# Two-layer fused transformer block: a weight load moved behind a stack load, four score banks in one tile, and one matmul group in another PSUM bank

**Trace summary.** One profiled execution on the slowest core, in us unless ns is written; L12 is line 12 of the kernel. 1 busy time (PEld: TensorE's weight loads), 2 busy tenths in 40 slices (PEclk: granted clock), 3 DMA queues, 4 the chain that ended last, 5 costly groups with the idle time before them and its releaser, 6 DMA issues.

```text
span 915.0 us, 17960 instructions
## 1 busy us (share of the span) xinstructions
PE 753.5 (82%) x6360; PEld 437.8 (48%) x6360; DVE 645.9 (71%) x1537; ACT 517.8 (57%) x1095; POOL 378.9 (41%) x612
## 2 busy tenths in 40 slices
PE   1956898878988988897898985888878978798996
PEld 1743655454545544335565752444434434255664
DVE  8874676848677686753876678689888788866443
ACT  2556456646575764563454654666777666554554
POOL 7314023444653542233453662314333432264654
PEclk9979689989999998779998997889999798768999
DMA  9004333141240403000000174145415532000111
GB/s 261 4 1 90 52 113 76 31 92 38 39 76 2 76 22 55 2 2 1 1 1 1 42 115 115 42 64 86 68 34 82 74 65 26 1 2 16 30 30 45
DMA packets 64857, 45.12 MB, mean 49 GB/s; under 512 B 9600, under 2 KB 63456, under 8 KB 64768
## 3 DMA queue, kind: packets, MB, share of 16 engines
q1 hardware_dynamic: 64768, 43.97, 24.3%
HBM read 30.34 MB, written 13.43 MB: 48 GB/s over the span
## 4 chain that ended last, share of the span: by engine, by line
PE 35%; DVE 19%; issue 18%; ACT 7%; POOL 7%; SPq 3%; DMA 3%; POOLq 0%; DVEq 0%; ACTq 0%
PE bank L902 5%; PE bank L1407 4%; POOL r L1709 4%; PE bank L887 4%; DVE pr L1082 4%; PE bank L867 3%; PE bank L813 3%; SPq L1165 3%; PE bank L923 3%; DVE rden L1093 2%; DMA ks<-bounce 2%; PE bank L847 2%; PE bank L249 2%; PE bank L1422 2%; DVE nd L1090 2%
## 5 line engine op out<-in xcount | busy, mean ns | idle before, releaser
L887 PE MATMUL bank<-qs,ks 114*128 114x328 f16 (+1 forms) x512 | 155.8, 333 | 23.9 <-ACT pr L978 11.2
L1056 DVE TENSOR_REDUCE mx<-bank 82x3 f32<-82x492 f32 (+1 forms) x192 | 112.6, 601 | 54.7 <-PE bank L847 54.2
L902 PE MATMUL bank<-pr,vp 82*32 82x164 f32 x2048 | 138.8, 348 | 11.3 <-ACT pr L981 11.1
L978 ACT ACTIVATE pr<-bank 82x328 f32<-82x328 f32 x256 | 107.7, 437 | 70.2 <-PE bank L887 67.3
L1082 DVE TENSOR_SCALAR pr<-bank 82x328 f32<-82x328 f32 x256 | 114.1, 483 | 25.0 <-PE bank L887 24.5
L1137 POOL TENSOR_TENSOR ol<-on,oh 128x164 f16<-128x164 f32 x64 | 32.1, 502 | 221.6 <-ACT oh L1015 221.6
L981 ACT ACTIVATE pr<-pr 82x1312 f32<-82x1312 f32 x64 | 82.9, 1296 | 38.7 <-DVE pr L1082 38.6
L847 PE MATMUL bank<-ks,qs 112*128 112x164 f16 x512 | 73.6, 254 | 23.3 <-DVE mx L1056 15.4
L887 PEld LDWEIGHTS bank<-qs,ks 114*128 114x128 f16 (+1 forms) x512 | 48.5, 102 | 81.3 <-DVE pr L1082 25.8
L902 PEld LDWEIGHTS bank<-pr,vp 82*32 82x32 f32 x2048 | 43.1, 114 | 85.1 <-issue 54.3
L1093 DVE RECIPROCAL rden<-nd 128x164 f32<-128x164 f32 x64 | 75.4, 1178 | 2.2
(11 more groups left out here) (227 smaller groups left out, 1626.8 us busy)
## 6 DMA issues: line engine op xcount, KB each, us to landing
qs<-bounce SPq DMA_DIRECT2D x112, 82.0 KB, 3.3
ks<-bounce SPq DMA_DIRECT2D x112, 82.0 KB, 4.0
bounce<-qkh SPq DMA_DIRECT2D x32, 164.0 KB, 2.4
bounce<-qkl SPq DMA_DIRECT2D x32, 164.0 KB, 2.9
out<-r SPq DMA_DIRECT2D x8, 320.0 KB
r<-in_txt SPq DMA_DIRECT2D x4, 512.0 KB, 10.0
r<-in_L_ffn_w SPq DMA_DIRECT2D x2, 1024.0 KB, 7.1
xs<-in_x SPq DMA_DIRECT2D x3, 576.0 KB, 7.2
```

The costliest lines, as they stand in the source:

```text
L887: pe.matmul(self.expb[g % self.ER][:, 0:T].rearrange("p (h q) -> p h q", h=2), ks_flat[par][0:self.KX, k0:k0 + P], qs_pair[par][0:self.KX, ...
L902: m = pe.matmul(self.avb[c][32 * jj:32 * jj + 32, hh * S:(hh + 1) * S], vp[par][:, bb, kt, c * JJ + jj, hh, :], pr[:, t % PR, jj, hh * S:( ...
L978: act.activation(pr[:, t % PR, jj, :], self.expb[g % self.ER][0:SH, 0:T], ACT.Exp, scale=DH ** -0.5).then_inc(s["ex"], 1)
L1056: v.tensor_reduce(mx[:, bb, qt, 8 * hh + p0:8 * hh + p0 + n], self.maxb[u % 2][0:SH, 0:n * S].rearrange("p (h k) -> p h k", h=n), AX.X, AL ...
```

**Old kernel.**

- median of 3 runs: 913.37 us
- profiled execution: 916.72 us, span 915.0 us
- TensorE busy (matmul): 753.5 us, 82%
- VectorE busy: 645.9 us, 71%
- ScalarE busy: 517.8 us, 57%
- GpSimd busy: 378.9 us, 41%
- mean granted TensorE clock: 0.901
- 378 to 409 us (end of the first attention): TensorE busy 28.71 us, ScalarE 19.81, VectorE 16.74; granted clock 0.67

**Reference program.**

```python
h = concat([tok(x), txt], axis=1)                      # (16, 164, 256)
h = h + attn0(layernorm(h))     # 16 heads of 16; q and k normalised per head; softmax(q k / 4) v; w_proj
h = h + ffn0(layernorm(h))      # gated: down(silu(gate(h)) * up(h)), hidden 768
h = h + attn1(layernorm(h))     # own norm; scores * scale, clipped to +-10; softmax; x + 0.1 * (out @ Wo.T + bo)
h = h + ffn1(layernorm(h))      # binarised weights, gelu, hidden 1024
```

**Change tried.** The four loads of the second attention's weights leave the end of tile 1 of SyncE's stream and stand in tile 2, after the stack of tile 3, between the second maxima rows of tile 2 and the first of tile 3. In the last tile of the first attention the scores go round banks 2, 3, 4 and 5 in place of 4 and 5; the first feed-forward's first matmuls, which use banks 2 and 3, wait for the exponentials that empty those banks. In the second attention q/k group 2 of tiles 2 and later goes to bank 1 in place of bank 0.

```diff
             def qk_bank(self, a, k):
-                return 1 if not self.first and a < 2 else k % 2
+                return k % 2 if self.first else int(a < 2 or k > 0)
...
+            def ring(self, i):
+                return 4 if self.first and i == LAST else self.ER
+
+            def score_bank(self, i, g):
+                return bank[2 + g % 4] if self.first and i == LAST else self.expb[g % self.ER]
...
             def scores(self, pe, i, g, bank_free=None):
...
-                if NS * i + g >= self.ER:
-                    pe.wait_ge(s["ex" if self.first else "cl"], NS * i + g - self.ER + 1)
+                if self.first and i == LAST and g < 2:
+                    pe.wait_ge(s["mx"], UPS * NT)
+                elif NS * i + g >= self.ring(i):
+                    pe.wait_ge(s["ex" if self.first else "cl"], NS * i + g - self.ring(i) + 1)
                 k0 = (c * JJ + jj) * T + bb * S + kt * SH
-                pe.matmul(self.expb[g % self.ER][:, 0:T].rearrange("p (h q) -> p h q", h=2), ks_flat[par][0:self.KX, k0:k0 + P],
+                pe.matmul(self.score_bank(i, g)[:, 0:T].rearrange("p (h q) -> p h q", h=2), ks_flat[par][0:self.KX, k0:k0 + P],
...
-                    act.activation(pr[:, t % PR, jj, :], self.expb[g % self.ER][0:SH, 0:T], ACT.Exp, scale=DH ** -0.5).then_inc(s["ex"], 1)
+                    act.activation(pr[:, t % PR, jj, :], self.score_bank(i, g)[0:SH, 0:T], ACT.Exp, scale=DH ** -0.5).then_inc(s["ex"], 1)
...
                     if i == 0:
                         sp.wait_ge(rows.s["plain"], NT)
                         ffn0.sp_load(sp)
+                    if i == 2:
+                        for n, w in enumerate((wq1, wk1, wv1, wo1)):
+                            sp.dma_start(raw_att1[:, n, :, :], w.rearrange("(c p) n -> p c n", p=P)).then_inc(att1.s["w_in"], 16)
                     if b < NT:
                         self.maxima_rows(sp, b, 0)
...
                     pe.wait_ge(s["wt"], self.NB)
-                    pe.wait_ge(self.att.s["mx"], UPS * NT)
+                    pe.wait_ge(self.att.s["ex"], NS * NT - 2)
...
                 for i in range(NT):
                     att0.sp_tile(sp, i)
-                    if i == 1:
-                        for n, w in enumerate((wq1, wk1, wv1, wo1)):
-                            sp.dma_start(raw_att1[:, n, :, :], w.rearrange("(c p) n -> p c n", p=P)).then_inc(att1.s["w_in"], 16)
```

More of the change, by code:

```diff
@@ L762, in fused_block @@
         assert 10 * T + 4 * D <= 3 * KD * F0 and 11 * T <= 3 * KD * F0
+        LAST = NT - 1
         class Attention:
@@ L1727, in fused_block @@
         att1.MEAN, att1.SPREAD = 15, 27
-        LAST = NT - 1
         with nc.allow_non_contiguous_dma(reason="rows of a head"), nc.Block() as block:
```

**Effect.** Faster: a run takes 0.6% less time than it did.

The median is 907.87 us over 22 runs (900.51 to 912.79), against 912.66 us over 22 runs of the kernel before (906.61 to 919.26). The ratio is 0.994, 95% interval 0.9916 to 0.9964, so the change takes about 5.5 us off (3.3 to 7.7); the two medians by themselves differ by 4.8 us. The profiled execution took 900.51 us, the fastest of the 22; its span is 898.8 us.

The account below looks back on a forecast made before the run. TensorE was taken to set the pace in the first attention, ScalarE close behind. Loads 6, score banks 1.5 and bank 1 for the q/k group 1 sum to 8.5 us off 913.4: 905.3 us predicted, range 901.5 to 909.5.

Parts of the forecast that it names:

- a moved load: First attention, tile 2: weight loads behind the stack shorten TensorE's key wait and hold the clock, 3.54 + 2.42 = about 6 us.
- four score banks in one tile: First attention, last tile: second half lets TensorE run ahead, 1.5 us, a fifth of ScalarE's 7.1 us wait for score matmuls.
- a moved matmul group: Second attention, third q/k group: bank 1 removes its 1.56 us wait; tiles 1 and 2 may keep half each, about 1 us.
- the slow stretch: First attention, tile 2, maxima matmuls to first score matmul after the variance: 7.35 us at lower clock, 4.93 one tile later.
- The risk named, lower-clock stretches elsewhere: Denser order brings lower-clock stretches elsewhere, 2.42 us each; four return the whole gain, at 915 us; chance of slower 0.04.

**Why the prediction was right, and which of its terms were not.**

**The total.** 905.3 us were forecast (901.5 to 909.5), 907.87 us measured. Direction and range hold, and the largest of the three terms is why. But the forecast summed 8.5 us from a moved load (6), four score banks in one tile (1.5) and a moved matmul group (1), and of the gain of about 5.5 us the first alone brings 3.7 (0.9 to 6.4) in repeated runs, while the two others, alone or together, brought nothing that can be measured. The forecast's middle, 2.6 us too low, is off by about what it counted for those two.

**Main cause: the weight loads no longer stand ahead of the stack.** The forecast said that moving four loads behind the stacked q and k would shorten TensorE's 4.03 us wait for the stacked keys in tile 2 and save the stretch at the lower clock behind it, about 6 us. The trace shows a wait of 1.36 us, the clock full behind it, and 5.09 us less between score matmuls 8 and 16 of that tile (17.66 to 12.57). With this part alone the kernel took 910.33 us against 913.31, ratio 0.996 (0.993 to 0.999). With everything except it, it took 913.17 us, ratio 0.9999 (0.9971 to 1.0027). So the mechanism was right and the term 0.9 us too large in the trace. The remaining wait was taken from the next tile (0.49 us), but the stack of tile 3 is issued 0.81 us after the first score matmul of tile 2, that of tile 4 only 0.32 us after the first of tile 3, and 1.36 us remain. The next tile's own wait rose too, from 0.49 to 0.99 us.

**The clock as part of a wait's price.** The forecast priced the slow stretch by the same work one tile later, 7.35 against 4.93 us, and the change gave back 7.35 - 4.94 = 2.41 us. The granted clock of the 6 us behind the wait went from 0.50 (1.2 GHz) to 1.00 (2.4 GHz). The Trainium skill, "TensorE: Matmul & The Clock Gate", section "Terms", puts the penalty at the time spent at the lower clock times one minus its share; by its half share the 6 us window at 0.50 would cost 3 us, an estimate by that page. The trace gives less, 2.41 us for the 7.35 us of work: a group of four value matmuls takes 1.06 us at the lower level and 0.60 at the full one, which is less than twice as long.

**Four score banks in the last tile: this step failed.** The forecast counted 1.5 us because ScalarE waited 7.1 us for score matmuls in the last tile of the first attention. It overlooked the wait in the diff that comes with the new banks: the first two scores now need the last row maxima read out of banks 2 and 3, and VectorE does that behind a 1.18 us reciprocal. TensorE stands 2.33 us (2.59 with the banks alone) and ScalarE 2.60 us at the start of the tile, where there was no wait. Over the tile ScalarE's waits for scores total 8.1 us with the banks alone, the new one among them, and 8.0 us before; the way from the last score matmul of the tile before to the last exponential takes 27.30 and 27.54 us. With the banks alone the kernel took 913.38 us, ratio 1.0009 (0.9983 to 1.0036). That this new wait is what cancels the gain is read from the traces; a kernel whose first scores stay in banks 4 and 5 was not tried.

**The third q/k group in bank 1: right about the moved wait, wrong about what is kept.** The forecast said that, in the second attention, the 1.56 us wait for VectorE's centring goes, that in tiles 3 to 5 the weight transposition waits instead, and that tiles 1 and 2 keep half: 1 us. The transposition does wait, 1.64 us in tile 3. But with this part alone steps 16 to 24 got shorter in tiles 4 and 5 (6.20 to 5.78 us each), by 0.23 us in tile 1, and not in tiles 2 and 3: about 1 us, the forecast's size by luck, in other tiles than it named. What it left out is tile 0, where the last three q/k groups of tile 2 follow each other in one step, now all in bank 1, and each waits for ScalarE's copy of the one before: steps 20 to 24 take 8.21 us in place of 7.17 to 7.28, which returns that 1 us. The kernel took 913.89 us with this part alone, ratio 1.0017 (0.9992 to 1.0043).

**The risk named, lower-clock stretches elsewhere,** did not return the gain. Where such stretches fall differs between kernels and traces also in code that is the same, and single traces differ by more than the change is worth: 898.8 to 915.0 us of span among eight traces.

**What stays open.** The whole change and the moved loads alone differ by 0.002 in ratio, with overlapping intervals, so whether the two bank changes add 1 or 2 us once the loads are moved isn't settled. In the three traces with four score banks, the stretch from the start of the last tile but one of the first attention to the start of the second attention takes 195.1 to 196.2 us, in the five others 199.6 to 201.1. Its granted clock was 0.93 to 0.94 against 0.87 to 0.91. With the banks alone the median did not move all the same, and its traced execution (911.15 us) was one of its faster ones, that of the kernel before (916.72 us) one of its slower. Whether the banks bring this clock about or the traced executions only happened to have it is open.

**What to carry to other kernels.**

One engine that issues all DMAs is a queue with an order: a bulk load that nobody needs for hundreds of microseconds belongs behind every small transfer that somebody is about to wait for, and its issue time counts beside its bytes. Price a wait of TensorE by the whole stretch up to the point where it is at full clock again, taken from the same work in another tile, and take the wait that will remain from the nearest equal case, with care. When buffers are reassigned, look at who empties them last and what stands ahead of that on its engine; and look for who claims the same bank next, in every tile and not only in the one whose wait is to go: a group that stands alone in one tile can stand between its neighbours in another.

**What the runs showed of the hardware.**

- TensorE's wait for the stacked keys in tile 2, at 4.03 us or more, was followed by the lower clock in all five kernels that had it; at 1.36 us (two kernels) and 2.73 us (one) it was not. The Trainium skill, "TensorE: Matmul & The Clock Gate", Part 1, says that the clock is gated by how busy the array has recently been and that activity releases it; the trace agrees, with 0.50 granted from 195 to 201 us behind the idle 4.03 us.
- A DMA issue costs though its data is small: four 32 KB loads ahead of a stack lengthened the wait for it by 1.37 us. The other seven eighths of the megabyte added 1.30 us against the kernel before, and up to 3.0 us against other kernels with the same four loads there, each read from one trace. The Trainium skill, "DMA: Bandwidth & Descriptors", section "Queues, rings and completion order", says that on each DMA engine descriptors are consumed in ring order. That the added bytes ahead of the stack lengthen the wait agrees with it.
- The same kernel varied from 900.51 to 912.79 us over 22 runs, 1.4%, more than twice the effect measured.
